# Transposing x1 by two 16 bit transfers in a two layer graph network kernel

## What was changed

Up to now four matmuls with the identity put the transposed x1 in PSUM, and ScalarE copied it to `x1t`. Now GpSimd copies x1 into two planes, the low and the high 16 bits of each number; SyncE issues two transposing transfers, one for each plane, within the on-chip memory; and ScalarE joins the two transposed planes to `x1t`, as a copy of 16 bit integers. The first graph still goes the old way. GpSimd's split stands after the variance of the first half, and the copy of x1 into `nodes` now follows it, ahead of the sixth sum for h. TensorE's wait for `wsum_kept` moves from the transposition to the projection.

```diff
+        halves = sb("halves", [N, 2, F], u16)
+        halves_t = sb("halves_t", [F, 2, N], u16)
@@ sync
+            def transpose_x1(s):
+                before = s - 1 if isinstance(s, int) else sy.snap(sy.to_reg(s - 1))
+                sy.wait_ge(filled, N_FILLED)
+                sy.wait_ge(x1_split, before)
+
+                sy.wait_ge(x1t_moved, before)
+                for k in range(2):
+                    sy.dma_start(halves_t[:, k, :], halves[:, k, :], transpose=True).then_inc(halves_in, 16)
...
+            transpose_x1(2)
             with sy.Fori(1, BATCH - SLOTS + 1) as s:
                 at = slot(sy, s)
+                transpose_x1(s + 2)
                 store(s, at)
...
             for s in range(BATCH - SLOTS + 1, BATCH + 1):
+                if s + 2 <= BATCH:
+                    transpose_x1(s + 2)
                 store(s, s % SLOTS)
@@ gpsimd
+            def split_x1(s, first):
+                moved = 0 if first else gp.snap(gp.to_reg((s - 2) * 32)) if not isinstance(s, int) else (s - 2) * 32
+                ready = s if isinstance(s, int) else gp.snap(gp.to_reg(s))
+                gp.wait_ge(filled, N_FILLED)
+                gp.wait_ge(x1_ready, ready)
+                if not first:
+
+                    gp.wait_ge(halves_in, moved)
+                gp.tensor_copy(halves[:, :, :], x1s[:, :].bitcast(u16).rearrange("n (f k) -> n k f", k=2)).then_inc(x1_split, 1)
@@ gpsimd, iteration
                 variance(s, 0)
+                if not last:
+                    split_x1(s + 1, first)
+                    keep_x1(s + 1, ahead)
                 add_uv(s, 5, first)
-                if not last:
-                    keep_x1(s + 1, ahead)
                 add_uv(s, 6, first)
@@ scalar
+            def join_x1t(s):
+                ac.wait_ge(halves_in, (s - 1) * 32)
+                ac.activation(x1t[:, :].bitcast(u16).rearrange("f (n k) -> f k n", k=2), halves_t[:, :, :], ACT.Copy).then_inc(x1t_moved, 1)
...
                     if p == 10 and not last:
-                        move_x1t(s + 1)
+                        join_x1t(s + 1)
@@ tensor
             def transpose_x1(s):
-
-                after_earlier(pe, wsum_kept, s - 2)
                 pe.wait_ge(x1_ready, s)
                 tiled(misc[:, 2, :], x1s[:, :], ident[:, :], True, True).then_inc(x1t_made, 1)
 
             def project(s):
+
+                after_earlier(pe, wsum_kept, s - 2)
                 pe.wait_ge(x1t_moved, s)
...
-                    if p == PE_TRANSPOSE and not last:
-                        transpose_x1(s + 1)
```

More of the change, by code:

```diff
@@ L7, in gnn_two_layer_kernel @@
     fp32 = mybir.dt.float32
+    u16 = mybir.dt.uint16
     ALU = mybir.AluOpType
@@ L44, in gnn_two_layer_kernel @@
     PE_LINEAR = 5
-    PE_TRANSPOSE = 9
     PE_PROJECT = 11
@@ L54, in gnn_two_layer_kernel, with sb @@
     with ctx:
-        def sb(name, shape):
-            return ctx.enter_context(nc.sbuf_tensor(name, shape, fp32))
+        def sb(name, shape, dtype=fp32):
+            return ctx.enter_context(nc.sbuf_tensor(name, shape, dtype))
         def pb(name, shape):
@@ L174, in gnn_two_layer_kernel @@
         x1t_made = sem("x1t_made")
+        x1_split = sem("x1_split")
+        halves_in = sem("halves_in")
         x1t_moved = sem("x1t_moved")
```

## The computation

```python
# layer 0: a normalized graph convolution
A_hat = A + I;  d = (sum(A_hat, -1) + 1e-6) ** -0.5
x1 = layernorm(x + relu((d[:, None] * A_hat * d[None, :]) @ x @ W.T + b))
# layer 1: one vector for every pair of nodes (i, j)
hi = x1 @ W1[:128];  hj = x1 @ W1[128:]
h = relu(hi[:, None, :] + hj[None, :, :] + b1)
y = layernorm(h @ W2 + b2) * gamma + beta
out = layernorm(x1 + einsum('ij,ijh->ih', adj, y))
```

## Baseline

| | |
|---|---|
| median of three runs | 2335.67 us |
| the profiled execution's own time | 2336.14 us |
| its span | 2334.3 us |
| TensorE matmul busy | 2315.4 us (99%) |
| VectorE busy | 2290.1 us (98%) |
| ScalarE busy | 2173.1 us (93%) |
| GpSimd busy | 1425.8 us (61%) |
| granted TensorE clock, mean | 0.999 of full speed |
| DMA, hardware queue of the loads and stores | 2.7% of 16 engines |

### Profiler output for the unedited kernel

How to read it: one execution, slowest core, us unless ns; L and a number is a source line. 1 busy time by engine, 2 the same in 40 slices (tenths; PEclk the granted TensorE clock), 3 DMA queues, 4 the chain that set the end, 5 groups by cost and what they waited for, 6 DMA issues and landing times.

```text
span 2334.3 us, 172541 instructions
## 1 busy us (share of the span) xinstructions
PE 2315.4 (99%) x72758; PEld 2095.7 (90%) x72758; DVE 2290.1 (98%) x8664; ACT 2173.1 (93%) x4490; POOL 1425.8 (61%) x2684
## 2 busy tenths in 40 slices
PE   7999999999999999999999999999999999999998
PEld 7899899998998999999999999999999999999997
DVE  7999999999999999999999999999999999999998
ACT  7999999999999999999999999999999999999996
POOL 4665665666656656666566665665666656656664
PEclk9999999999999999999999999999999999999999
DMA  1000000000000000000000000000000000000000
GB/s 27 9 13 9 13 13 8 13 9 13 13 8 13 13 9 13 9 13 13 8 13 12 9 13 8 13 13 9 13 11 11 13 9 13 13 8 13 10 9 7
DMA packets 39030, 26.86 MB, mean 12 GB/s; under 512 B 4528, under 2 KB 38448, under 8 KB 38448
## 3 DMA queue, kind: packets, MB, share of 16 engines
q1 hardware_dynamic: 37584, 17.06, 2.7%
q10 hardware_dynamic: 864, 0.33, 0.1%
HBM read 13.18 MB, written 4.19 MB: 7 GB/s over the span
## 4 chain that ended last, share of the span: by engine, by line
PE 98%; ACT 1%; DVE 0%; DMA 0%; ACTq 0%; issue 0%; POOL 0%; POOLq 0%; DVEq 0%
PE ring L812 76%; PE contr L829 19%; PE misc L797 3%; ACT a L691 0%; ACT h L682 0%; PE misc L838 0%; DMA b1c<-in_b 0%; PE ring L803 0%; ACTq L767 0%; ACT h L674 0%; ACT h L668 0%; DVE acc L498 0%; ACT uv L696 0%; POOLq L54 0%; POOL ahat_t L284 0%
## 5 line engine op out<-in xcount | busy, mean ns | idle before, releaser
L812 PEld LDWEIGHTS ring<-w2m,h 128*32 128x32 f32 x65536 | 1888.8, 110 | 187.3 <-issue 184.3
L812 PE MATMUL ring<-w2m,h 128*32 128x128 f32 x65536 | 1929.0, 273 | 1.0 <-ACT a L691 0.8
L458 DVE BATCH_NORM_STATS2 st<-a 128x6 f32<-128x256 f32 x4096 | 1447.4, 410 | 18.0 <-ACT a L691 17.8
L691 ACT ACTIVATE a<-ring 128x1024 f32<-128x1024 f32 x1024 | 1209.1, 1181 | 130.9 <-PE ring L812 128.6
L353 POOL TENSOR_TENSOR uplusv<-uv 128x512 f32<-128x512 f32 x637 | 665.0, 1044 | 548.5 <-DVE h L450 547.8
L450 DVE TENSOR_SCALAR h<-uv 128x128 f32<-128x128 f32 x3456 | 813.6, 287 | 1.4 <-ACT uv L699 1.4
L829 PE MATMUL contr<-a,z 128*32 128x512 f32 x4096 | 577.5, 592 | 0.0
L682 ACT ACTIVATE h<-uv 128x128 f32<-128x128 f32 x1548 | 497.1, 415 | 0.1
L674 ACT ACTIVATE h<-uplusv 128x512 f32<-128x512 f32 x637 | 410.8, 645 | 0.3 <-POOL uplusv L353 0.3
L668 ACT ACTIVATE h<-uv 128x128 f32<-128x128 f32 x640 | 263.3, 411 | 0.0
L829 PEld LDWEIGHTS contr<-a,z 128*32 128x32 f32 x4096 | 168.5, 110 | 3.1 <-issue 3.0
(11 more groups left out here) (83 smaller groups left out, 1113.7 us busy)
## 6 DMA issues: line engine op xcount, KB each, us to landing
adjn<-in_adj SPq DMA_DIRECT2D x64, 64.0 KB, 1.8
nodes<-in_x SPq DMA_DIRECT2D x64, 64.0 KB, 2.0
adjt<-in_adj_t SPq DMA_DIRECT2D x64, 64.0 KB, 2.7
out<-adjn SPq DMA_DIRECT2D x64, 64.0 KB, 1.6
ident<-in_ident ACTq DMA_DIRECT2D x1, 64.0 KB, 2.3
w0t<-in_w_t ACTq DMA_DIRECT2D x1, 64.0 KB, 2.2
b0r<-in_b ACTq DMA_DIRECT2D x1, 64.0 KB, 3.1
w2raw<-in_w SPq DMA_DIRECT2D x1, 64.0 KB, 2.9
```

Source lines behind the costliest of these rows:

```text
L458: last = ve.bn_stats(st[:, n0:n0 + 2, :].rearrange("p e c -> p (e c)"), a[:, g, 2 * b * HID:2 * (b + 1) * HID])
L691: ac.activation(a[:, 2 * p:2 * p + 2, :].rearrange("p g x -> p (g x)").rearrange("p (c w e) -> p c e w", c=4, e=2), ring[:, r:r + 2, :].re ...
L812: last = pe.matmul(ring[c:c + 32, 2 * TURN[p] + half, HID * e:HID * (e + 1)], h[:, p % HRING, half * UNITS + e, c:c + 32], w2m[:, :], star ...
```

## A guess before measuring

It took PE, 98% of the chain, as setting the pace, with little room on ScalarE. Of 4.6 us stall, 2.0 waiting and 0.9 catch-up left 1.7 us a pass, 107 us over 63: near 2440; predicted 2435 us, range 2345 to 2550.

## Timing with the edit

Slower: a run takes 10.6% more time than it did.

The changed kernel took 2583.48 us (median of four runs, 2582.95 to 2584.89), the kernel before 2335.97 us beside it. The ratio is 1.106, with a 95% interval of 1.104 to 1.108: 247.5 us more, or 3.93 us in each of the 63 passes that hold the change.

The account below looks back on a forecast made before the run.

Parts of the forecast that it names:

- Its sum, 107 us: Whole kernel: 1.7 us of unabsorbed stall a pass, over 63 passes 107 us, giving near 2440 us.
- The direction: Whole kernel: slower, chance 0.88, against 0.07 for faster and 0.05 for within 0.2%.
- the length of the way: GpSimd's variance to x1t: split 0.55 us, two issues 0.7, landing 3; ScalarE stands 4.5 us before the join.
- what would absorb the stall: ScalarE's waiting of 2.0 us and a 0.9 us catch-up by VectorE and GpSimd reduce 4.6 us to 1.7 a pass.
- The matmuls with the identity: TensorE's chain: removing them saves 0.22 us a pass, 14 us over 63 passes at most, giving 2322 us.
- ScalarE's 2.0 us of idle time: ScalarE's copies of the ring: it waited for PE 128.6 us in all, 2.0 us a pass, absorbing part of the stall.
- The catch-up of 0.9 us: VectorE and GpSimd, slowed less, gain some 0.9 us against ScalarE, so the split comes earlier.
- the project's wait: TensorE's project, right after products 11, also waits for x1t; no separate size was given.
- The way to the other side: Transfers land within 2 us, the stall fits ScalarE's idle 2.0 us, PE's 14 us show: 2325 us; faster 0.07.

## Afterwards

### Why the prediction missed its size

The prediction said slower, near 2435 us, 2345 to 2550. It was slower, 2583.48 us. (Its sum, 107 us on 2335.67 us, is 2443 us.) The direction and the length of the way were right; the term for what would absorb the stall was wrong.

**The main cause.** The way from x1s to x1t (GpSimd's variance and split, SyncE's two issues, the landing, ScalarE's join) no longer ends in time, and ScalarE, which works in order, stands before the join (321 us in all) with the copy of pair 10 behind it. VectorE, 98% busy before, waits for that copy: its idle time ahead of the statistics went from 18.0 to 255.3 us, and with 11.3 us of more busy time this is 248.6 us, against 247.5 us of loss. With the split and both transfers kept but nothing waiting for them, the kernel took 2336.22 us against 2336.25 us before. With the split moved ahead of GpSimd's variance it took 2462.29 us, and with one transfer instead of two 2496.09 us. These took 1.95 and 1.39 us a pass off the way, in the mean of 63 passes, and 1.92 and 1.39 us a pass came back.

The 11.3 us of more busy time lie in VectorE's work on h next to GpSimd's two copies of x1: three operations took 0.84 us (1237.13 us in the changed kernel's timeline), where the kernel before has 0.66 us:

```profile
1119.10 0.66 DVE L450 TENSOR_SCALAR h<-uv 128x128 f32<-128x128 f32 x3
```

With nothing waiting for the transfers VectorE was as much busier, at no cost in time, as TensorE set the pace. With VectorE setting the pace it counts, 0.18 us a pass.

**The matmuls with the identity: right.** Their 0.22 us a pass were named as the most that could be won. They were won nowhere, as TensorE no longer set the pace: it was 92% busy instead of 99%.

**The length of the way: right, by errors that cancel.** The prediction had the halves in 4.3 us after GpSimd's variance; it was 4.4 us in the mean of 63 passes, and 3.99 us (1237.12 to 1241.11) in the quickest. The issues were taken at 0.34 us each, from the plain loads, and a transposing issue took 1.10 us or more. The landing was taken at 3 us behind both issues; it was 2.4 us in the median, counted from the start of an issue, so that the second issue lies within it. The split took 0.40 us instead of 0.55. The Trainium skill, "DMA: Bandwidth & Descriptors", the section on the anatomy of one DMA, puts a fixed part of about 2.0 us on a transfer issued by GpSimd, most of it the wait until the write is confirmed. The trace has SyncE's queue, and 32 KB that landed 2.3 us after the issue at the least, which is near to it. The Trainium skill, "VectorE: DVE Perf Modes", the section on the three transpose paths, gives 390 ns for TensorE and 1309 ns for the DMA with 128x128 bf16. The traces agree on the order: TensorE's transposition of x1 in float32 took 0.48 us before. For the DMA 2.3 us pass here from the issue to the landing of one plane, at the least, and that decides.

**What would absorb the stall: this step failed.** The prediction took 4.6 us of stall, let ScalarE's 2.0 us of idle time swallow as much, and let VectorE and GpSimd catch up by 0.9 us against ScalarE. That is 2.9 us absorbed, and left 1.7 us a pass; measured were 3.93 us. In the mean of 63 passes ScalarE starts to write x1t 8.00 us after the end of x1s, where it was 3.34 us before, and needs 0.24 us more for it: 4.9 us of stall, of which 1.0 us was absorbed.

ScalarE's 2.0 us were its waits for TensorE in all the copies of a pass. These waits fell from 128.6 to 62.3 us, so 1.05 us a pass were absorbed and not 2.0. Between x1t and the copy of pair 10 stands only this one, 0.7 us, and it is gone in the changed kernel:

```profile
1120.65 1.17 ACT L691 ACTIVATE a<-ring 128x1024 f32<-128x1024 f32 x1 [0.72 <-PE ring L812]
```

The catch-up of 0.9 us had the wrong sign. ScalarE was free for x1t 0.11 us before the end of the variance in the kernel before, and 0.67 us before it in the changed kernel, in the mean of 63 passes. So VectorE and GpSimd fell back by 0.56 us against ScalarE. From the end of x1s to the end of the variance it stayed 3.57 us (3.58 us before), and GpSimd cannot get ahead of VectorE, whose statistics it follows.

Behind the copy stands VectorE, which had 44 us of idle time in all before (2334.3 less 2290.1 us), 0.7 us a pass. What reaches it is lost. These windows of the changed kernel (busy time of TensorE, its weight loads, VectorE, ScalarE, GpSimd) show that VectorE is at its limit everywhere but in the stretch of the wait:

```profile
1227.00:1237.00 10.00, 10.00 (x311) 8.37 (x307) 10.00 (x40) 8.24 (x15) 5.40 (x11) 1.00 0.02 5
1237.00:1247.00 10.00, 6.95 (x180) 5.43 (x173) 6.50 (x24) 5.89 (x14) 3.98 (x10) 0.83 0.04 8
1247.00:1257.00 10.00, 10.00 (x332) 8.83 (x323) 9.93 (x40) 10.00 (x23) 5.79 (x11) 1.00 0.02 5
1257.00:1267.00 10.00, 10.00 (x329) 8.83 (x322) 10.00 (x37) 10.00 (x23) 7.98 (x16) 1.00 0.11 30
```

**TensorE's wait and its clock: seen in part.** The prediction named the project's wait, not the clock. After the wait the clock was granted at 0.50 in the 2.6 us from 1241.70 us. Keeping TensorE busy with 12 matmuls in the wait held it at 1.00, and the kernel took 2587.33 us, no less than without them, so the clock cost nothing.

**The way to the other side** was that the stall fits into ScalarE's idle time. It needed transfers that land within 2 us, and VectorE and GpSimd further ahead of ScalarE. The transfers took 2.3 us at the least, and the two engines fell back by 0.56 us.

**What stays open.** With the join behind the copy of pair 10 instead of ahead of it the kernel took 2508.33 us, 1.19 us a pass less, where 1.8 us were expected. So the order on ScalarE explains a part of what the stall costs; how the rest divides between TensorE's wait for x1t and ScalarE's new order is not shown.

### What to carry to other kernels

Before slack is allowed to absorb a wait, follow what stands behind the waiting instruction in its engine's order, up to the engine that is full; the loss is what that engine waits, and of the slack of the engines between, take what lies on the way to it, not the sum over a pass: here 1.0 us was absorbed where 2.9 were counted on. When a step of a loop between graphs is handed from one engine to four, add up the whole way, each issue included, and compare it with the time that the consumer's place in its order leaves. A half clock behind a wait need not cost anything: here the kernel was no faster without it.

### What the runs showed of the hardware

- A transposing transfer of a 128x128 plane of 16 bit numbers kept SyncE 1.10 us in its issue, where a plain 64 KB load kept it 0.34 us; the second one right behind it took 1.22 us in the median, and both together 2.37 us in one pass and 3.32 us in another. They landed 2.3 to 4.4 us after the start of their issue.
- After TensorE had idled from 1238.7 to 1241.7 us, its granted clock was 0.50, the 1.2 GHz level, until about 1244.8 us; in the kernel with one transfer, after a wait of 1.39 us in one pass, it was 1.00. The Trainium skill, "TensorE: Matmul & The Clock Gate", Part 1, has these two levels, 1.2 GHz for an idle array and 2.4 GHz for a busy one; the trace agrees, with its 0.50 and 1.00 of full speed.
- GpSimd's copy of 256 16 bit elements took 0.40 us, the copy of 128 float32 elements 0.29 us; ScalarE's join of 256 took 0.49 us, against 0.25 us for 128 float32 elements from PSUM.
- Three of VectorE's operations on 128x128 float32 took 0.84 us while GpSimd copied x1 twice beside them, and 0.66 us in the same place of the kernel before; VectorE's busy time rose by 11.3 us over 63 passes.
